# One maximum for two tiles of h, hidden tiles made in pairs, and a new order of the step lists

## The chip, the cores and the metric

The kernel runs on one core of a Trainium2 chip. The metric is the device time of one execution in microseconds (us), as a median of several runs. The core's engines are named as in the profile: PE (TensorE, matrix products), DVE (VectorE), ACT (ScalarE), POOL (GpSimd), and SP, which issues the transfers.

## The reference

The input x has 32 images of 96 channels and 56 by 56 pixels. Two residual blocks follow each other. The first (cosine clustering) works on quadrants: each image is folded into 2 by 2 quadrants of 784 pixels.

```python
x = x + conv(_ln_c(x))            # per pixel: normalised over the 96 channels
# conv, in each quadrant and each of 8 heads of 48 features:
#   f, v = Wf x + bf, Wv x + bv
#   centres = 4 by 4 average pools of f and v (16 centres)
#   sim = sigmoid(beta + alpha * cosine(centre, token)); only the largest of the 16 is kept per token
#   agg = (sum over tokens of sim * v + pooled v) / (sum of sim + 1); out = sim * agg, then Wp out + bp
t = tokens(x)
t = t + ffn(_ln_t(t))
# ffn: h = t @ sign(W1 - mean).T + b1          (384 hidden features)
#      h = clip(h * 128 / (max|h| + 1e-5), ...)  with one max|h| for every group of 6 images
#      h = gelu(h); y = h @ sign(W2 - mean).T + b2; y is scaled and clipped in the same way by max|y|
```

The images form 5 groups of 6 (24 quadrants), and 2 images (8 quadrants) are left over, to which the second block adds nothing. The maximum max|h| needs all of h of a group before one element of it can be scaled; this is what the change is about.

## The kernel before

For each group there are two passes. In the **first pass** a slot of a software pipeline is run 24 times; in each slot the engines work on four quadrants that are at different stages, named X (layer norm, features of the centres), M (norms of the features, cosine scores), A (sigmoid, maximum, aggregation, residual) and R (second layer norm, h, max|h|). The phases are 4, 3, 2 and 0 quadrants ahead. Each engine has its own list of steps, in `attention`, and it runs the steps of a slot in the order of that list; a step is written (phase, lag, function), where lag 1 means that the step belongs to a quadrant whose lag-0 steps ran in the slot before. The engines wait for each other by semaphores only: `done(engine, name, q)` waits until step `name` is finished for quadrant q, `reached` waits for a count. Nothing else sets an order: an engine that waits holds up everything behind it in its list.

In the **second pass** h is made again for 48 half quadrants, scaled, put through gelu, and multiplied by W2. The change leaves that pass alone.

The lines that matter in a slot of the first pass, in the order of time on PE:

- `sim_back(0)` and `sim_back(1)` (L996) transpose the similarities of A into PSUM banks 4 and 5. ACT copies them to SBUF in `copy_sim(0)` and `copy_sim(1)` (L525). `aggregate` (L1003) overwrites bank 4, and so waits for `copy_sim(0)`.
- ACT writes the normalised tokens nT of R in `normalise("t")` (L457 with nT), 4 and then 3 tiles; PE transposes them in `t_back(0)` and `t_back(1)` (L1033) into banks 6 and 7. ACT makes the fp16 high part in `n_high` (L536), DVE the low part in `n_low` (L761).
- `scores` (L971), then `hidden_tiles` (L1040): h of a quadrant is 6 tiles u = 0..5 of 128 by 392, each made by two matmuls, tile u in bank 6 + u % 2. DVE takes the largest absolute value of each in `h_largest` (L769). A tile waits until the maximum of the tile before the last has been taken, so the two banks alternate.
- `project` (L1013), `x_back(0)` and `x_back(1)` (L911; they transpose what ACT wrote in `normalise("x")`, L457 with xnT, whose factors mo_x come from POOL's `moments`, L373 to L388), `spread` (L1023), `centers` (L919, needs DVE's `pooled`, L653).
- `features` (L963), 7 tiles; ACT squares each in `squares` (L488), DVE sums the squares in `norms` (L678), tiles 0 to 3 and then 4 to 6.
- `to_tokens("t")` (L900 from xbuf) needs DVE's `residual` (L750), for an even quadrant that of the next quadrant too; it writes banks 6 and 7, and so waits for all maxima of the quadrant before.
- DVE's `finish` (L807) adds the second pass's result of the group before to the residual; it runs in all groups but the first.

Of the kernel before, what the change touches and what calls it, by code (L numbers as in the profile page):

```python
# [61 lines left out]
def build(nc, x, Wf, bf, Wv, bv, Wp, bp, alpha, beta, W1, b1, W2, b2, consts, out):  # L62
# [3 lines left out]
    with ctx:  # L66
        def sb(name, shape, dt=f32):
            return ctx.enter_context(nc.sbuf_tensor(name, shape, dt))
# [36 lines left out]


        mo = {s: sb(f"mo_{s}", [TN, 2, 10, T]) for s in "xt"}
        hmax = sb("hmax", [128, GQ * 2 * FC])
        ymax = sb("ymax", [C, GQ * 2])
        gam = sb("gam", [128, 2, 2])  # L110
        ahead = sb("ahead", [128, 1])
# [240 lines left out]
        def _(pool):  # L352
# [67 lines left out]
                return step  # L420

            def attention(g, part):
                return [(A, 0, marks), (X, 1, center_norms), (R, 0, clipped(g, part), FINAL),
                        (R, 0, moments("t", EPS_T), FFN), (X, 0, moments("x", EPS_C)), (X, 0, center_squares)]

            def group(g, part):
                pipeline(pool, g, part, attention(g, part))
# [15 lines left out]
        def _(act):  # L443
# [26 lines left out]
            def copy_x(part):  # L470

                _, _, lo, hi, end = BANKS[part]

                def step(k, q, place, use):
                    done(act, "xn_ps" + end, q)
                    if part == 0:
                        done(act, "s_ps", q - 2)
                    nc.scalar.copy(xn[:, k % 2, lo:hi], bank(part, C + 1, hi - lo))\
                        .then_inc(S["xn_copied" + end], 1)
                return step  # L480
# [103 lines left out]
        def _(dve):  # L584
# [176 lines left out]
                    v.tensor_tensor(low, bank(6 + half, C + 2, hi - lo), high, ALU.subtract).then_inc(S["n_lo" + end], 1)  # L761
                return step

            def h_largest(u0, u1):
                def step(k, q, place, use):
                    for u in range(u0, u1):
                        reached(dve, h_ps, q * (2 * FC) + u + 1)
                        o = hmax[:, bass.ds(place * (2 * FC) + u, 1)]
                        v.tensor_reduce(o, bank(6 + u % 2, 128, HT), AX.X, ALU.max, apply_absolute_value=True)\  # L769
                            .then_inc(h_max, 1)  # L770
                    if u1 == 2 * FC and place == GQ - 1:
                        reached(dve, h_max, (q + 1) * (2 * FC))
# [39 lines left out]
                return step if part == "last" else one  # L812

            def attention(g, part):
                return [(M, 1, cosine), (R, 1, h_largest(2, 3), FFN), (X, 1, pooled), (R, 1, h_largest(3, 4), FFN),
                        (A, 0, maxima), (X, 1, centers), (R, 1, h_largest(4, 6), FFN), (A, 1, residual(0)),
                        (A, 1, residual(1)), (X, 1, center_floor), (R, 0, stats("t", 6, g), FFN), (M, 0, norms(0, TA)),
                        (A, 0, masked), (X, 0, stats("x", 0)), (M, 0, norms(TA, T)), (R, 0, finish(part), FINAL),
                        (M, 0, norm_guess), (A, 0, summed), (M, 0, norm_part), (R, 0, n_low(0), FFN),
                        (M, 0, norm_factors), (R, 0, n_low(1), FFN), (M, 0, norm_inverse),  # L820
                        (R, 0, h_largest(0, 2), FFN), (A, 0, denominators)]
# [35 lines left out]
        def _(pe):  # L857
# [25 lines left out]
            def to_tokens(s, b0, g=0):  # L883

                def step(k, q, place, use):
                    if s == "x":
                        done(pe, "x_side", q)
                        done(pe, "q_done", q - 1)
                    else:
                        done(pe, "t_done", q + 1 - k % 2)  # L890
                        reached(pe, h_max, q * (2 * FC))
# [51 lines left out]
            def end_of_group(g):  # L943
                def step(k, q, place, use):
                    if q == g * GQ + GQ - 1 + X:
                        reached(pe, h_max, (g + 1) * (GQ * 2 * FC) - 1)
                        unread(4)
                return step

# [92 lines left out]
                             start=part == 0, stop=part == 1)  # L1042
                return ins

            def hidden_tiles(u0, u1):
                def step(k, q, place, use):
                    for u in range(u0, u1):
                        if u < 2:
                            done(pe, "n_lo0" if u == 0 else "n_lo", q)
                        if u >= 2:  # L1050
                            reached(pe, h_max, q * (2 * FC) + u - 1)
                        hidden(bank(6 + u % 2, 128, HT), place, u // FC, u % FC).then_inc(h_ps, 1)
                return step

            def attention(g):
                return [(A, 1, project), (X, 1, x_back(0)), (R, 1, hidden_tiles(2, 3), FFN), (X, 1, x_back(1)),
                        (R, 1, hidden_tiles(3, 4), FFN), (A, 1, spread(0)), (R, 1, hidden_tiles(4, 5), FFN),
                        (A, 1, spread(1)), (X, 1, centers), (R, 1, hidden_tiles(5, 6), FFN), (M, 0, features(0, 2)),
                        (X, 1, center_products), (M, 0, features(2, 3)), (R, 0, to_tokens("t", 6, g), FFN),
                        (M, 0, features(3, 4)), (A, 0, marks_back), (X, 1, end_of_group(g), FFN),  # L1060
                        (M, 0, features(4, 5)), (X, 1, q_back), (M, 0, features(5, 6)), (A, 0, find_first),
                        (X, 0, to_tokens("x", 0)), (M, 0, features(6, 7)), (A, 0, sim_back(0)), (A, 0, sim_back(1)),
                        (A, 0, aggregate), (R, 0, t_back(0), FFN), (A, 1, fill(2), FILL), (X, 1, fill(2), FILL),
                        (R, 0, t_back(1), FFN), (M, 0, scores), (R, 0, hidden_tiles(0, 2), FFN)]

            def column_to_row(n, i):

# [12 lines left out]
            def group(g, part):  # L1080
                pipeline(pe, g, part, attention(g))
                def up(k, i, place):
                    reached(pe, b_high, i - 1)
                    for c in range(FC):
                        ins = hidden(bank(3 - 3 * (k % 2) + c, 128, HT), place, k % 2, c)
                    ins.then_inc(bh_ps, 1)
                    if place == 0 and k == 0:
                        row_to_column(2 * g + 1, 0)
                        done(pe, "q_done", g * GQ + (GQ - 1 + X))

                def down(k, i, place):
# [9 lines left out]
                reached(pe, h_max, g * (GQ * 2 * FC) + GQ * 2 * FC)  # L1101
# [30 lines left out]
```

## Time and profile before

| | |
|---|---|
| median of 3 runs | 3002.28 us (3002.17 to 3008.85) |
| the profiled execution | 3013.11 us, its span 3011.3 us |
| mean granted TensorE clock | 0.988 |
| PE busy | 2836.4 us, 94% of the span |
| DVE busy | 2695.2 us, 90% |
| ACT busy | 2246.1 us, 75% |
| POOL busy | 1561.1 us, 52% |

Busy time is a union of an engine's instructions. On PE the ends of matmuls are modelled and neighbours overlap, so that a short wait may not show as idle time; the distance from one start to the next tells more. The first passes take about 440 us each, the second passes some 105 to 110 us each.

### The profile page before, as it was taken

Reading aid. Unit: us, or ns where it says so; the run is one execution under the profiler, and the core shown is the slowest. Engines: PE = TensorE matmul, PEld = TensorE weight load, DVE = VectorE, ACT = ScalarE, POOL = GpSimd, SP = SyncE. Lnnn points to the kernel's source line nnn. Section 1 sums busy time; section 2 is a strip of 40 time slices with the busy share of each in tenths; the row PEclk is TensorE's granted clock in tenths of the full one; section 3 lists DMA queues with packets and bytes.
Section 4 is the critical chain, followed back from the end, with each engine's and each line's share of the span. In section 5 each row is a group of like instructions: output and inputs, shape, how many; then the busy total and the mean of one; then the engine's idle time right before and its main releaser. Section 6 shows DMA issues by size and latency. Waiting matters only on the chain.

```text
span 3011.3 us, 62497 instructions
## 1 busy us (share of the span) xinstructions
PE 2836.4 (94%) x20998; PEld 1931.7 (64%) x20998; DVE 2695.2 (90%) x6308; ACT 2246.1 (75%) x4894; POOL 1561.1 (52%) x2739
## 2 busy tenths in 40 slices
PE   3999999999999999999999999999999999999987
PEld 2666666656666666666666556666665666666555
DVE  3689989899999989999999999999989999998976
ACT  2577777897777779777777987777779777777963
POOL 1344444575555543455555665555543555554854
PEclk9899999999999999999999999999999999999989
DMA  1011111002222210122222002222210222221025
GB/s 45 17 34 34 33 41 34 9 17 66 66 65 66 65 49 1 49 65 66 66 65 58 25 17 65 65 71 73 69 33 3 72 72 66 66 65 50 1 73 153
DMA packets 30930, 154.27 MB, mean 51 GB/s; under 512 B 6483, under 2 KB 6804, under 8 KB 30612
## 3 DMA queue, kind: packets, MB, share of 16 engines
q1 hardware_dynamic: 30612, 150.28, 18.0%
q8 instruction: 169, 2.77, 0.4%
q14 instruction: 149, 1.22, 0.1%
HBM read 75.60 MB, written 74.66 MB: 50 GB/s over the span
## 4 chain that ended last, share of the span: by engine, by line
PE 68%; ACT 15%; POOL 6%; issue 6%; DVE 5%; SPq 0%; DMA 0%; POOLq 0%; DVEq 0%; ACTq 0%
PE ps L963 20%; PE ps L1040 10%; ACT nT L457 9%; PE ps L1023 6%; PE ps L971 6%; PE ps L900 5%; PE ps L911 4%; ACT turns L560 4%; POOL turns L433 4%; PE ps L1096 3%; PE ps L919 3%; PE ps L1033 2%; DVE turns L838 2%; PE ps L1013 2%; PE ps L987 2%
## 5 line engine op out<-in xcount | busy, mean ns | idle before, releaser
L488 ACT ACTIVATE sq<-ps 112x384 f32<-112x384 f32 x896 | 444.8, 497 | 562.5 <-PE ps L963 547.6
L963 PE MATMUL ps<-wfT,xn 97*112 97x384 f32 x1792 | 736.4, 509 | 3.1 <-ACT sq L488 3.1
L1040 PE MATMUL ps<-tok,w1T 98*128 98x392 f16 x2880 | 617.9, 330 | 8.9 <-ACT turns L563 8.7
L396 POOL TENSOR_TENSOR csq<-cbd 96x128 f32<-96x128 f32 x128 | 50.6, 396 | 803.9 <-DVE cbd L662 803.9
L433 POOL CAST turns<-turns 128x392 f16<-128x392 f32 x240 | 319.8, 1346 | 205.1 <-ACT turns L560 201.1
L678 DVE TENSOR_REDUCE n<-sq 112x32 f32<-112x1536 f32 (+1 forms) x256 | 395.2, 1544 | 22.5 <-ACT sq L488 22.3
L1040 PEld LDWEIGHTS ps<-tok,w1T 98*128 98x128 f16 x2880 | 277.2, 100 | 182.9 <-issue 52.9
L769 DVE TENSOR_REDUCE hmax<-ps 128x1 f32<-128x392 f32 x720 | 380.8, 556 | 3.4
L457 ACT ACTIVATE xnT<-ps,mo_x 112x96 f32<-112x96 f32 x896 | 302.8, 442 | 98.1 <-POOL mo_x L388 98.1
L838 DVE SCALAR_TENSOR_TENSOR turns<-turns 128x1176 f16<-128x1176 f32 x240 | 331.0, 1379 | 0.0
L560 ACT ACTIVATE turns<-ps,scale 128x1176 f32<-128x1176 f32 x240 | 323.2, 1346 | 2.2 <-DVE scale L792 1.1
L963 PEld LDWEIGHTS ps<-wfT,xn 97*112 97x112 f32 x1792 | 272.5, 181 | 79.9 <-ACT sq L488 8.4
L1096 PE MATMUL ps<-turns,w2T 128*96 128x392 f16 x1440 | 288.4, 337 | 23.0 <-DVE turns L838 22.3
L457 ACT ACTIVATE nT<-ps,mo_t 112x96 f32<-112x96 f32 x840 | 284.3, 448 | 0.0
L1003 PE MATMUL ps<-sim,xnT 112*97 112x128 f32 x1792 | 228.1, 280 | 42.5 <-ACT turns L525 42.4
L644 DVE BATCH_NORM_STATS2 st_t<-ps 112x6 f32<-112x96 f32 x840 | 150.3, 251 | 111.1 <-PE ps L900 111.1
L1096 PEld LDWEIGHTS ps<-turns,w2T 128*96 128x96 f16 x1440 | 160.2, 123 | 135.1 <-DVE turns L838 91.7
L1003 PEld LDWEIGHTS ps<-sim,xnT 112*97 112x97 f32 x1792 | 200.6, 165 | 69.4 <-ACT turns L525 69.4
L408 POOL TENSOR_TENSOR eq<-sig,top 112x896 bf16<-112x896 f32 x128 | 219.1, 1712 | 48.4 <-DVE top L722 48.4
L1023 PE MATMUL ps<-turns,aggp 128*96 128x448 f32 (+1 forms) x512 | 219.3, 513 | 2.4 <-ACT aggp L504 1.7
L971 PE MATMUL ps<-Q,xn 97*112 97x128 f32 x1792 | 217.0, 273 | 0.6 <-ACT sq L488 0.6
L971 PEld LDWEIGHTS ps<-Q,xn 97*112 97x112 f32 x1792 | 203.3, 177 | 1.5 <-ACT sq L488 1.2
(140 smaller groups left out, 5859.9 us busy)
## 6 DMA issues: line engine op xcount, KB each, us to landing
xbuf<-in_x SPq DMA_DIRECT2D x64, 588.0 KB, 4.8
out<-xbuf SPq DMA_DIRECT2D x64, 588.0 KB, 6.0
turns<-out SPq DMA_DIRECT2D x60, 588.0 KB, 6.4
out<-turns SPq DMA_DIRECT2D x60, 588.0 KB, 4.4
tok<-in_L_ffn_W SPq DMA_DIRECT2D x2, 142.5 KB
cst<-in_constants SPq DMA_DIRECT2D x1, 195.0 KB
wf<-in_L_conv_Wf SPq DMA_DIRECT2D x1, 144.0 KB
tok<-in_L_conv_Wv SPq DMA_DIRECT2D x1, 144.0 KB
```

Of the source, the lines that this page charges most:

```text
L433: nc.gpsimd.tensor_copy(ghi[:, k % 3, HT:2 * HT], gel[:, k % 3, HT:2 * HT]).then_inc(b_mid, 1)
L457: ins = nc.scalar.activation(dst, bank(b0 + part, TN, C, (t - t0) * C), ACT.Identity, bias=m[:, 9, t:t + 1], scale=m[:, 8, t:t + 1])
L488: nc.scalar.activation(sq[:, t, :], bank(2 + t % 2, TN, D), ACT.Square).then_inc(f_sq, 1)
L560: nc.scalar.activation(gel[:, k % 3, :].rearrange("p (c n) -> p c n", c=FC), ps[:, h:h + 3, 0:HT], ACT.Gelu, scale=scale[:, 0:1]).then_inc ...
L678: ins = v.reduce_sum(n2[:, t0 * HEADS:t1 * HEADS], sq[:, t0:t1, :].rearrange("p t (h d) -> p (t h) d", d=HD), AX.X)
L838: v.scalar_tensor_tensor(glo[:, k % 2, :], gel[:, k % 3, :], QCLIP, ghi[:, k % 3, :], ALU.min, ALU.subtract).then_inc(b_lo, 1)
L963: mm(bank(2 + t % 2, TN, D), xn[:, k % 2, t * TN:(t + 1) * TN], wfT[:, :], start=True, stop=True)\
L971: ins = mm(tile_bank(2, TN, HM, t), xn[:, k % 2, t * TN:(t + 1) * TN], Q[:, k % 2, :], start=True, stop=True)
L1003: ins = mm(bank(4, C + 1, HM), xnT[:, k % 4, t, :], sim[:, k % 2, t * HM:(t + 1) * HM], start=t == 0, stop=t == T - 1)
L1023: mm(bank(4 + part, C, hi - lo), aggp[:, :], simT[:, lo:hi], start=True, stop=True)\
L1040: ins = mm(dst, w1T[:, c * 128:(c + 1) * 128], tok[:, bass.ds(place, 1), part, s * HT:(s + 1) * HT].rearrange("p a n -> p (a n)"), start=p ...
L1096: ins = mm(bank(6 + k % 2, C, HT), w2T[:, c, :], part[:, s, c * HT:(c + 1) * HT], start=n == 0, stop=n == 2 * FC - 1)
```

## The change

Two kinds of edit are made together. First, DVE takes one maximum over both banks (784 values of each partition) where it took two maxima of 392, so that hmax has 3 columns for a quadrant instead of 6; PE makes tiles 2p and 2p + 1 one after the other, in `hidden_pair(p)`, and waits first until the pair before has been read. Second, the lists on PE, DVE, ACT and POOL have a new order.

```diff
-            def h_largest(u0, u1):
+            def h_largest(p):
                 def step(k, q, place, use):
...
+                    reached(dve, h_ps, q * (2 * FC) + 2 * p + 2)
+                    o = hmax[:, bass.ds(place * FC + p, 1)]
+                    v.tensor_reduce(o, ps[:, 6:8, 0:HT], AX.XY, ALU.max, apply_absolute_value=True).then_inc(h_max, 1)
...
-            def hidden_tiles(u0, u1):
+            def hidden_pair(p):
                 def step(k, q, place, use):
-                    for u in range(u0, u1):
+                    reached(pe, h_max, q * FC + p)
+                    for u in range(2 * p, 2 * p + 2):
                         if u < 2:
                             done(pe, "n_lo0" if u == 0 else "n_lo", q)
-                        if u >= 2:
-                            reached(pe, h_max, q * (2 * FC) + u - 1)
                         hidden(bank(6 + u % 2, 128, HT), place, u // FC, u % FC).then_inc(h_ps, 1)
...
-                        (X, 1, q_placed), (M, 0, squares(5, 7)), (A, 0, copy_sim(0)),
...
+                        (M, 0, squares(5, 6)), (A, 0, copy_sim(0)), (M, 0, squares(6, 7)),
```

In the lists of POOL and at the ends of ACT's list, `center_squares` and `copy_x(1)` move from one end to the other with their lag changed, which leaves a steady slot as it was; `fill` steps (idle matmuls of the last, shorter part) move too. The table rows of a steady slot are shown as the program has them. In them the first name is what is written, the second what is read, then the size of the output and the number of equal instructions in a row.

On ACT, from the last squares of a slot to the features' normalisation of the next, before:

```order
L499 COPY Q<-ps 97x128
L488 ACTIVATE sq<-ps 112x384 x2
L525 COPY turns<-ps 128x448
L457 ACTIVATE nT<-ps,mo_t 112x96 x7
L536 CAST tok<-ps 98x448
L536 CAST tok<-ps 98x336
L525 COPY turns<-ps 128x336
L457 ACTIVATE xnT<-ps,mo_x 112x96 x7
```

and now:

```order
L499 COPY Q<-ps 97x128
L488 ACTIVATE sq<-ps 112x384
L525 COPY turns<-ps 128x448
L488 ACTIVATE sq<-ps 112x384
L457 ACTIVATE nT<-ps,mo_t 112x96 x7
L525 COPY turns<-ps 128x336
L536 CAST tok<-ps 98x448
L536 CAST tok<-ps 98x336
L457 ACTIVATE xnT<-ps,mo_x 112x96 x7
```

The last square (tile 6) now stands behind `copy_sim(0)` and ahead of nT, and `copy_sim(1)` stands ahead of the two casts of `n_high`.

On PE, from the aggregate to the second tile of features, before (line numbers of before):

```order
L1003 MATMUL ps<-sim,xnT 97x128 x7
L1033 MATMUL ps<-cst,nT 98x112 x7
L971 MATMUL ps<-Q,xn 112x128 x7
L1040 MATMUL ps<-tok,w1T 128x392 x4
L1013 MATMUL ps<-V,uT 32x97 x8
L911 MATMUL ps<-cst,xnT 97x112 x4
L1040 MATMUL ps<-tok,w1T 128x392 x2
L911 MATMUL ps<-cst,xnT 97x112 x3
L1040 MATMUL ps<-tok,w1T 128x392 x2
L1023 MATMUL ps<-turns,aggp 96x448
L1040 MATMUL ps<-tok,w1T 128x392 x2
L1023 MATMUL ps<-turns,aggp 96x336
```

and now (three lines further up in the file: L1037 is L1040 of before):

```order
L1000 MATMUL ps<-sim,xnT 97x128 x7
L1030 MATMUL ps<-cst,nT 98x112 x7
L968 MATMUL ps<-Q,xn 112x128 x7
L1037 MATMUL ps<-tok,w1T 128x392 x4
L1010 MATMUL ps<-V,uT 32x97 x8
L908 MATMUL ps<-cst,xnT 97x112 x7
L1037 MATMUL ps<-tok,w1T 128x392 x4
L1020 MATMUL ps<-turns,aggp 96x448
L1020 MATMUL ps<-turns,aggp 96x336
L916 MATMUL ps<-cenx,wfT 96x16 x4
L960 MATMUL ps<-wfT,xn 112x384
L1037 MATMUL ps<-tok,w1T 128x392 x4
```

No tile of h stands between the two halves of `x_back` any more; pair 1 follows both, and pair 2 stands between features 0 and 1, where tile 5 stood ahead of feature 0.

On DVE, from the cosine to the residual's end, now (before, single maxima stood behind the cosine and behind `pooled`, and two ahead of both residuals):

```order
L717 TENSOR_TENSOR cosb<-ps,ninv 112x896
L653 TENSOR_REDUCE cenx<-xn 97x16
L768 TENSOR_REDUCE hmax<-ps 128x1
L722 TENSOR_REDUCE top<-sig 112x56
L662 TENSOR_TENSOR cbd<-ps,cst 96x128
L750 SCALAR_TENSOR_TENSOR xbuf<-ps,bpc,xbuf 96x16x28
L768 TENSOR_REDUCE hmax<-ps 128x1
L750 SCALAR_TENSOR_TENSOR xbuf<-ps,bpc,xbuf 96x12x28
```

The second half of the residual, which tells that a quadrant is finished, now stands behind the maximum of pair 2. Further on in the slot `n_low(1)` moves ahead of the three small steps of `norm_factors`.

## Rows read from the trace of the kernel before

**Rows 1.** Window, length, busy us of PE, PEld, DVE, ACT, POOL; 8 and 10 slots.

```profile
255.51:400.68 145.17, 141.37 (x1136) 100.88 (x1136) 130.59 (x345) 108.23 (x265) 67.71 (x152) 1.00 0.12 35
1361.12:1544.90 183.78, 178.72 (x1420) 125.22 (x1420) 170.48 (x441) 135.69 (x331) 100.24 (x200) 1.00 0.24 67
```

**Rows 2.** Chain that ended last, one slot: start, us, what.

```profile
1328.82 0.67 PE ps L1040 x4
...
1341.89 0.40 PE ps L996 x4
...
1342.74 2.38 ACT nT L457 x7
1345.12 0.05 issue
1345.16 0.49 PE ps L1033 x3
```

**Rows 3.** Timeline of ACT, that slot: start us, busy us, instruction, idle before.

```profile
1324.37 2.37 ACT L457 ACTIVATE nT<-ps,mo_t 112x96 f32<-112x96 f32 x7
...
1327.66 0.44 ACT L525 COPY turns<-ps 128x336 f32<-128x336 f32 x1
1328.52 2.36 ACT L457 ACTIVATE xnT<-ps,mo_x 112x96 f32<-112x96 f32 x7 [0.42 <-POOL mo_x L388]
...
1331.50 0.44 ACT L478 COPY xn<-ps 97x336 f32<-97x336 f32 x1
...
1341.93 0.49 ACT L488 ACTIVATE sq<-ps 112x384 f32<-112x384 f32 x1 [1.21 <-PE ps L963]
1342.32 0.53 ACT L525 COPY turns<-ps 128x448 f32<-128x448 f32 x1
```

**Rows 4.** Timeline of PE, that slot.

```profile
1329.97 0.63 PE L911 MATMUL ps<-cst,xnT 112*97 112x112 f32 x4
1330.43 0.50 PE L1040 MATMUL ps<-tok,w1T 98*128 98x392 f16 x2
1330.93 0.53 PE L911 MATMUL ps<-cst,xnT 112*97 112x112 f32 x3
1331.30 0.50 PE L1040 MATMUL ps<-tok,w1T 98*128 98x392 f16 x2
...
1336.82 0.74 PE L900 MATMUL ps<-cst,xbuf 96*112 96x96 f32 x7
```

**Rows 5.** Timeline of DVE, that slot.

```profile
1325.52 1.02 DVE L807 SCALAR_TENSOR_TENSOR turns<-tok,scale,turns 96x784 f32<-96x784 f32 x1
...
1329.19 1.04 DVE L769 TENSOR_REDUCE hmax<-ps 128x1 f32<-128x392 f32 x2
...
1331.97 0.97 DVE L653 TENSOR_REDUCE cenx<-xn 97x16 f32<-97x784 f32 x1 [0.21 <-ACT xn L478]
...
1335.46 1.15 DVE L750 SCALAR_TENSOR_TENSOR xbuf<-ps,bpc,xbuf 96x448 f32<-96x448 f32 x2
...
1342.64 1.33 DVE L678 TENSOR_REDUCE n<-sq 112x24 f32<-112x1152 f32 x1
```

**Rows 6.** Timeline of POOL, a slot of group 0 and that slot of group 2.

```profile
256.99 0.21 POOL L384 TENSOR_TENSOR mo_x<-mo_x 112x7 f32<-112x7 f32 x1
...
1325.50 0.21 POOL L381 TENSOR_TENSOR mo_x<-mo_x 112x7 f32<-112x7 f32 x1
1325.85 0.76 POOL L384 TENSOR_TENSOR mo_x<-mo_x 112x7 f32<-112x7 f32 x1
```

**Rows 7.** Timeline of DVE and POOL in the last part.

```profile
2902.75 3.87 DVE L807 SCALAR_TENSOR_TENSOR turns<-tok,scale,turns 96x784 f32<-96x784 f32 x4
...
2903.93 2.16 POOL L386 TENSOR_TENSOR mo_x<-mo_x,halfpow 112x7 f32<-112x7 f32 x1
```

**Rows 8.** Window, length, POOL's casts (L433) in the second passes of groups 0, 1.

```profile
561.00:671.00 110.00, 83.99 (x48) 1.00 0.01 2
1118.00:1224.00 106.00, 33.89 (x48) 0.98 0.01 2
```

More of the change, by code:

```diff
@@ L107, in build @@
         mo = {s: sb(f"mo_{s}", [TN, 2, 10, T]) for s in "xt"}
-        hmax = sb("hmax", [128, GQ * 2 * FC])
+        hmax = sb("hmax", [128, GQ * FC])
         ymax = sb("ymax", [C, GQ * 2])
@@ L422, in attention @@
             def attention(g, part):
-                return [(A, 0, marks), (X, 1, center_norms), (R, 0, clipped(g, part), FINAL),
-                        (R, 0, moments("t", EPS_T), FFN), (X, 0, moments("x", EPS_C)), (X, 0, center_squares)]
+                return [(X, 1, center_squares), (A, 0, marks), (X, 1, center_norms), (R, 0, clipped(g, part), FINAL),
+                        (R, 0, moments("t", EPS_T), FFN), (X, 0, moments("x", EPS_C))]
             def group(g, part):
@@ L539, in attention @@
             def attention(part):
-                return [(X, 1, copy_x(1)), (A, 0, sigmoid), (M, 0, squares(0, 2)), (X, 0, gather),
-                        (M, 0, squares(2, 4)), (X, 1, q_scaled), (A, 0, copy_eq), (M, 0, squares(4, 5)),
-                        (X, 1, q_placed), (M, 0, squares(5, 7)), (A, 0, copy_sim(0)),
-                        (R, 0, normalise("t", 6, 0), FFN), (R, 0, normalise("t", 6, 1), FFN),
-                        (R, 0, n_high(0, part), FFN), (R, 0, n_high(1, part), FFN), (A, 0, copy_sim(1)),
-                        (X, 0, normalise("x", 0, 0)), (X, 0, normalise("x", 0, 1)), (X, 0, copy_x(0)), (A, 0, shares)]
+                return [(A, 0, sigmoid), (M, 0, squares(0, 2)), (X, 0, gather), (M, 0, squares(2, 4)),
+                        (X, 1, q_scaled), (A, 0, copy_eq), (M, 0, squares(4, 5)), (X, 1, q_placed),
+                        (M, 0, squares(5, 6)), (A, 0, copy_sim(0)), (M, 0, squares(6, 7)),
+                        (R, 0, normalise("t", 6, 0), FFN), (R, 0, normalise("t", 6, 1), FFN), (A, 0, copy_sim(1)),
+                        (R, 0, n_high(0, part), FFN), (R, 0, n_high(1, part), FFN), (X, 0, normalise("x", 0, 0)),
+                        (X, 0, normalise("x", 0, 1)), (X, 0, copy_x(0)), (A, 0, shares), (X, 0, copy_x(1))]
             act.wait_ge(w_loaded, 16 * LOADS)
@@ L762, in n_low @@
                 return step
-            def h_largest(u0, u1):
+            def h_largest(p):
                 def step(k, q, place, use):
-                    for u in range(u0, u1):
[L767 to L772, printed above, removed]
+                    reached(dve, h_ps, q * (2 * FC) + 2 * p + 2)
+                    o = hmax[:, bass.ds(place * FC + p, 1)]
+                    v.tensor_reduce(o, ps[:, 6:8, 0:HT], AX.XY, ALU.max, apply_absolute_value=True).then_inc(h_max, 1)
+                    if p == FC - 1 and place == GQ - 1:
+                        reached(dve, h_max, (q + 1) * FC)
                         largest(hmax[:, :], 0, 128)
@@ L814, in attention @@
             def attention(g, part):
[L815 to L821, printed above, removed]
+                return [(M, 1, cosine), (X, 1, pooled), (R, 1, h_largest(1), FFN), (A, 0, maxima), (X, 1, centers),
+                        (A, 1, residual(0)), (R, 1, h_largest(2), FFN), (A, 1, residual(1)), (X, 1, center_floor),
+                        (R, 0, stats("t", 6, g), FFN), (M, 0, norms(0, TA)), (A, 0, masked), (X, 0, stats("x", 0)),
+                        (M, 0, norms(TA, T)), (R, 0, finish(part), FINAL), (M, 0, norm_guess), (A, 0, summed),
+                        (M, 0, norm_part), (R, 0, n_low(0), FFN), (R, 0, n_low(1), FFN), (M, 0, norm_factors),
+                        (M, 0, norm_inverse), (R, 0, h_largest(0), FFN), (A, 0, denominators)]
             def group(g, part):
@@ L890, in step @@
                         done(pe, "t_done", q + 1 - k % 2)
-                        reached(pe, h_max, q * (2 * FC))
+                        reached(pe, h_max, q * FC)
                         if place == 0 and g > 0:
@@ L945, in step @@
                     if q == g * GQ + GQ - 1 + X:
-                        reached(pe, h_max, (g + 1) * (GQ * 2 * FC) - 1)
+                        reached(pe, h_max, (g + 1) * (GQ * FC))
                         unread(4)
@@ L1055, in attention @@
             def attention(g):
-                return [(A, 1, project), (X, 1, x_back(0)), (R, 1, hidden_tiles(2, 3), FFN), (X, 1, x_back(1)),
-                        (R, 1, hidden_tiles(3, 4), FFN), (A, 1, spread(0)), (R, 1, hidden_tiles(4, 5), FFN),
-                        (A, 1, spread(1)), (X, 1, centers), (R, 1, hidden_tiles(5, 6), FFN), (M, 0, features(0, 2)),
+                return [(A, 1, fill(2), FILL), (A, 1, project), (X, 1, x_back(0)), (X, 1, x_back(1)),
+                        (R, 1, hidden_pair(1), FFN), (A, 1, spread(0)), (A, 1, spread(1)), (X, 1, centers),
+                        (M, 0, features(0, 1)), (R, 1, hidden_pair(2), FFN), (M, 0, features(1, 2)),
                         (X, 1, center_products), (M, 0, features(2, 3)), (R, 0, to_tokens("t", 6, g), FFN),
-                        (M, 0, features(3, 4)), (A, 0, marks_back), (X, 1, end_of_group(g), FFN),
+                        (M, 0, features(3, 4)), (X, 1, end_of_group(g), FFN), (A, 0, marks_back),
                         (M, 0, features(4, 5)), (X, 1, q_back), (M, 0, features(5, 6)), (A, 0, find_first),
                         (X, 0, to_tokens("x", 0)), (M, 0, features(6, 7)), (A, 0, sim_back(0)), (A, 0, sim_back(1)),
-                        (A, 0, aggregate), (R, 0, t_back(0), FFN), (A, 1, fill(2), FILL), (X, 1, fill(2), FILL),
-                        (R, 0, t_back(1), FFN), (M, 0, scores), (R, 0, hidden_tiles(0, 2), FFN)]
+                        (A, 0, aggregate), (R, 0, t_back(0), FFN), (R, 0, t_back(1), FFN), (M, 0, scores),
+                        (X, 1, fill(2), FILL), (R, 0, hidden_pair(0), FFN)]
             def column_to_row(n, i):
@@ L1098, in down @@
                     ins.then_inc(by_ps, 1)
-                reached(pe, h_max, g * (GQ * 2 * FC) + GQ * 2 * FC)
+                reached(pe, h_max, g * (GQ * FC) + GQ * FC)
                 column_to_row(2 * g + 1, 0)
```

1 line of the change is left out of this document (removed).

## The prediction

> **What bounds the kernel now.** I read the windows of steady stretches first, to get the length of a slot: 8 slots of group 0 take 145.17 us, 18.15 each, and 10 slots of group 2 take 183.78 us, 18.38 each [rows 1]. In both PE is busy for 97% of the time, at full granted clock; DVE for 90 and 93%. There are 120 full slots, 24 in each group, some 2200 of the 3013 us. Then the chain that ended last: the reader is to see that PE's work alone does not close the loop of a slot. It runs over PE to the first half of `sim_back` (L996, end 1342.29), through ACT's copy of it, into ACT's seven nT (1342.74, 2.38 us), and back to PE at 1345.16, where the second half of `t_back` starts 0.05 after the last nT [rows 2]. So when ACT gets to nT decides when PE goes on. Last the timelines of one slot, engine by engine, where I look for what each edit moves and what waits there. All times below are those of the slot that begins near 1324 us, and distances from start to start are used, since neighbours overlap.
>
> **The change, part by part.** *The last square ahead of nT.* Now tile 6's square starts at 1341.93 and `copy_sim(0)` at 1342.32 [rows 3]. The copy gains nothing by going first: its input ends at 1342.29 [rows 2], and it starts 0.03 after that. But the square, which used 1.21 us of waiting [rows 3], now falls between the copy and nT. It costs the 0.39 us from 1341.93 to 1342.32. nT's end moves from 1326.74 to 1327.13, PE's second half of `t_back` from 1326.80 to 1327.18, and everything behind it on PE by 0.39, as PE waited there already.
>
> *Pairs on PE.* The matmuls are the same, so PE's work is the same; 0.335 us for a tile (0.67 for two [rows 2]). Now tile 2 fills a hole: the first half of `x_back` starts at 1329.97, tile 2 at 1330.43, and the second half not before 1330.93, when ACT's xnT (1328.52 + 2.36) is there; the tile needs only 0.335 of these 0.50 [rows 3, 4]. So 0.17 us of waiting is hidden there. After the change PE reaches `x_back` at 1329.95 + 0.39 = 1330.34, needs 0.46 for the first half, 0.37 for the second [rows 4], less some 0.08 for one turn from h to `x_back` saved, and comes to pair 1 at about 1331.09. Before, it came to tile 3 at 1331.30 with one tile less to do. Net: 1331.09 + 0.335 - 1331.30 = +0.13 us. Next is whether xnT is in time. ACT was free 0.42 us before it, waiting for POOL's mo_x [rows 3]. On POOL L384 takes 0.76 us in group 2 and 0.21 in group 0 [rows 6]; group 0 has no `finish` (L807), and in group 2 L384 ends 0.07 after L807 (1325.52 + 1.02) does [rows 5]. I read this as POOL held up by DVE. DVE will come to L807 later (next), so mo_x comes 0.55 earlier and xnT starts when ACT is there, between 1328.1 and 1328.5 (the slack of 0.42 takes up the 0.39). Its second half is then done by 1330.5 to 1330.9, and PE wants it at 1330.80.
>
> *DVE's maxima.* One maximum of 784 values instead of two of 392. The trace has none from both banks. From above: twice a single, 1.04 for two in a row plus their overlap, 1.11; from below: two in a row, 1.04 less the overlap, some 0.94. I take 0.97, that of `pooled`, which reduces 784 values over two axes [rows 5]. It saves DVE about 0.06 us a pair, 0.2 a slot, which is worth nothing by itself: DVE has idle time. The place of the maxima matters more.
>
> *DVE's chain.* The sums of tiles 4 to 6 (L678, 1342.64) wait for the late square: 1342.32 + 0.42 + 0.49 + 0.03 = 1343.26, 0.62 later [rows 3, 5]. Behind it stand L807, the norm's small steps and `n_low`; with the second `n_low` ahead of three small steps, 0.13 more, the first maximum moves from 1329.19 to 1329.94, and with it the cosine, by 0.68 after the shorter maximum. PE makes pair 0 at 1329.04 and needs only `n_low`, which is out by then. `pooled` waits for ACT's last copy of xn, now 1331.50 to 1331.94 [rows 3]. That copy follows two others on ACT, of which the first waits for `x_back`'s first half, now 0.37 later; I get its end at 1332.21, `pooled` 1332.24 to 1333.21, PE's `centers` at 1333.26. PE would be there at 1333.12. So +0.14, and the slot is at +0.27. From the start of `pooled` to the end of the residual DVE now needs 4.64 us (1331.97 to 1335.46 + 1.15) with three single maxima in it [rows 5]; two pairs in their place make it 4.97, so the residual ends at 1332.24 + 4.97 = 1337.21. For even quadrants PE's `to_tokens("t")` needs it: at 1337.27, where PE would be at 1336.82 + 0.27 = 1337.09 [rows 4]. So +0.45 for even quadrants and +0.27 for odd ones, 0.36 in the mean. From there to the next aggregate the lists are as before, up to the copy.
>
> *Group 0* has no L807, so POOL gives nothing back and PE has no hole at `x_back`: there the same walk gives +0.42 and +0.59, mean 0.50.
>
> *The rest at nothing.* `copy_sim(1)` ahead of `n_high` fills a wait of ACT's and is needed only by `project`, behind pair 0; without that cover it would cost its 0.44 [rows 3]. The changed lags of `center_squares` and `copy_x(1)` leave a steady slot as it was. At the end of a group the last pair's maximum is longer, and the scaling waits for the slot's rest, some 0.4 us in each group, 2 in all.
>
> **Sum.** 96 slots at 0.36 = 34.6; 24 at 0.50 = 12; ends 2: +48.6 us. The profiled execution took 3013.11, 10.8 us over the median of 3002.28; POOL's casts in the second pass run in two rhythms, 84 and 34 us in all, and the pass takes some 4 us more in the first, in this execution groups 0, 2 and 4 (two of the five passes: [rows 8]). That accounts for most of the difference and is not of the change, so I add the sum to the median: **3051 us**, 1.6% slower. A pair's maximum at 1.11 instead of 0.97 would put 0.28 more on even quadrants, 13 us.
>
> **The rivals.** *Only PE's own loop counts* (DVE's waits at `centers` and `to_tokens` do not come): +0.13 in groups 1 to 4, +0.31 in group 0, together 20 us: 3022. It needs `pooled` 0.14 and the residual 0.2 us earlier than I get them; my sums are no better than 0.1 each. Chance 0.13.
>
> *L807 holds POOL up again, at a worse place.* By my walk L807 starts at 1326.15 and POOL's power (L386), one step behind L384, at 1326.13. Should L807 be first by enough, the power runs only after 1327.17, 0.5 later than now (L384's end 1326.61 [rows 6]), xnT starts at 1329.0 and PE's second half of `x_back` at 1331.4: some +0.7 a slot, 96 x 0.7 + 14 = 81: 3083. For it: in the last part the power stretched to 2.16 us when it began inside L807s [rows 7]. Against: L381 starts 0.02 before L807 in each of these slots and keeps its 0.21 [rows 5, 6]. Chance 0.17.
>
> *The power holds L807 up.* If POOL's power, being first, kept DVE out until it ends near 1327.6, L807 and all behind it would come 1.5 us later, `n_low` would hold up pair 0, and pair 0's maximum pair 1: about +1.5 a slot, 158 us: 3160. Against it: in the last part four L807s run in 3.87 us, at their common pace, while one power lies across them [rows 7]. Chance 0.03. The Trainium skill (SBUF — State Buffer, section "SBUF: two separate sides") says that VectorE with two SBUF inputs and GpSimd share a pair of ports, and that whichever starts first keeps it for the whole instruction. For L384 the trace agrees, it ends 0.07 us after L807 [rows 5, 6]; for the power it does not [rows 7].
>
> *Faster.* The end of `sim_back` is modelled. Should the copy have waited for the square and not for PE, it would start up to 0.39 earlier by going first, nT would keep its time, and PE would save the 0.17 and 0.08 at `x_back`: 0.25 x 96 = 24, 2978. It decides once the copy starts 0.15 earlier. Against it: a distance of 0.03 from PE's end to the copy's start leaves no room. Chance 0.04.
>
> *No difference*, by an error of mine that takes the square off the chain: chance 0.05.
>
> **The numbers.** My walk, 3035 to 3065, has 0.58. The range leaves out the faster case, the unchanged one and the power's: 3020 to 3088. A change of 0.3%, 9 us, is about what the measurement of this kernel can tell. Faster 0.04, same 0.06 (of the loop-only case a little lies here too), slower 0.90.
>
> **What would show it.** Right: slots of 18.65 to 18.85 us in turn; the last square directly ahead of nT; PE's wait before the second half of `t_back` 0.4 longer; L384 back at 0.21 in all groups and xnT no more waiting for mo_x; DVE waiting some 0.6 before the second L678; maxima of 0.97. Wrong: slots of 18.4 or less, or a copy that starts well before 0.03 after `sim_back`; POOL's power or L807 stretched beyond 1.5 and 1.02; waits for `h_max` on PE ahead of a pair, which by this walk has 0.2 us to spare at pair 1 (maximum of pair 0 ends at 1330.91) and 0.5 at pair 2.

## The result and the profile after

The changed kernel takes **3046.32 us** (median of 4 runs, 3044.95 to 3052.39) where the kernel before takes 3002.23 in the same comparison: the ratio is 1.0145 with a 95% interval of 1.0126 to 1.0165, so it is 44 us slower. The forecast was 3051, between 3020 and 3088.

Two slots of group 0 and two of group 2, as windows that run from the start of one aggregate to that of the second next (window, length, busy us of PE, PEld, DVE, ACT, POOL):

```profile
309.32:346.65 37.33, 35.84 (x284) 24.70 (x284) 32.64 (x80) 26.79 (x67) 16.88 (x39) 1.00 0.12 34
1357.75:1395.08 37.33, 35.85 (x284) 24.69 (x284) 33.99 (x82) 26.91 (x67) 19.02 (x41) 1.00 0.24 66
```

A slot is 18.67 us in the mean now, and as long in group 0, which has no `finish`, as in the others; before it was 18.15 and 18.38 [rows 1]. PE has the same 284 matmuls in two slots as before, so the time is added waiting, not work. Part of the waiting is counted as busy: two slots of group 0 had 35.34 us of PE before and have 35.84 now, two of group 2 had 35.74 and have 35.85 [rows 1]. The chain that ended last (start, us, what), one slot:

```profile
1357.59 0.50 ACT sq L488
1358.09 2.27 ACT nT L457 x7
...
1360.40 0.49 PE ps L1030 x3
...
1375.37 0.40 PE ps L993 x4
1375.77 0.02 issue
1375.79 0.03 ACT turns L525
```

The loop is that of before [rows 2] with one link more: the late square (L488) stands between ACT's copy and nT. The copy itself starts 0.02 us after the end of `sim_back` (1375.77), as it did (0.03); going first gave it nothing. The timelines of the engines in that slot (start, busy us, instruction, idle before), PE first:

```profile
1357.75 1.77 PE L1000 MATMUL ps<-sim,xnT 112*97 112x128 f32 x14 [0.34 <-ACT turns L525]
1359.43 0.59 PE L1030 MATMUL ps<-cst,nT 112*98 112x112 f32 x4
1360.40 0.49 PE L1030 MATMUL ps<-cst,nT 112*98 112x112 f32 x3 [0.38 <-ACT nT L457]
...
1363.49 0.91 PE L908 MATMUL ps<-cst,xnT 112*97 112x112 f32 x7
1364.24 0.83 PE L1037 MATMUL ps<-tok,w1T 98*128 98x392 f16 x4
1364.98 1.56 PE L1020 MATMUL ps<-turns,aggp 128*96 128x448 f32 x4
...
1369.05 0.28 PE L924 MATMUL ps<-cst,csq 96*128 96x1 f32 x2
```

The second half of `t_back` starts 2.65 us after the aggregate, where it started 2.27 after it (1326.80 - 1324.53). The halves of `x_back` (L908) run in one go, with no wait between them. DVE, ACT and POOL:

```profile
1358.12 1.35 DVE L678 TENSOR_REDUCE n<-sq 112x24 f32<-112x1152 f32 x1 [0.55 <-ACT sq L488]
1359.39 1.02 DVE L805 SCALAR_TENSOR_TENSOR turns<-tok,scale,turns 96x784 f32<-96x784 f32 x1
...
1363.19 0.97 DVE L768 TENSOR_REDUCE hmax<-ps 128x1 f32<-128x784 f32 x1
...
1365.29 0.97 DVE L653 TENSOR_REDUCE cenx<-xn 97x16 f32<-97x784 f32 x1
```

```profile
1357.59 0.50 ACT L488 ACTIVATE sq<-ps 112x384 f32<-112x384 f32 x1
...
1360.19 0.49 ACT L525 COPY turns<-ps 128x336 f32<-128x336 f32 x1
1360.51 0.94 ACT L536 CAST tok<-ps 98x448 f16<-98x448 f32 x2
1361.27 2.46 ACT L457 ACTIVATE xnT<-ps,mo_x 112x96 f32<-112x96 f32 x7
...
1364.58 0.35 ACT L504 ACTIVATE aggp<-ps,rden 128x96 f32<-128x96 f32 x1
```

```profile
1359.06 0.21 POOL L384 TENSOR_TENSOR mo_x<-mo_x 112x7 f32<-112x7 f32 x1
1359.35 1.50 POOL L386 TENSOR_TENSOR mo_x<-mo_x,halfpow 112x7 f32<-112x7 f32 x1
```

The reader is to see three things that follow from each other. DVE waits 0.55 us for the late square; `finish` (L805 here) therefore starts at 1359.39, 0.04 us behind POOL's power, and L384 is back at 0.21 us from 0.76 [rows 6]; and xnT starts without a wait for mo_x, where ACT waited 0.42 us [rows 3].

### The profile page after: what moved, and what is told of

The parts are those of the page before. It is cut to its first block, busy times and chain, and to the rows that moved or that the text cites. A ratio compares the mean times of both kernels' runs of the same rounds, so it can differ in the third digit from the quotient of the medians.

```text
span 3044.6 us, 62256 instructions
## 1 busy us (share of the span) xinstructions
PE 2843.7 (93%) x20998; PEld 1906.9 (63%) x20998; DVE 2683.7 (88%) x5948; ACT 2226.6 (73%) x4894; POOL 1458.8 (48%) x2739
## 4 chain that ended last, share of the span: by engine, by line
PE 74%; ACT 13%; DVE 4%; issue 4%; POOL 3%; SPq 0%; DMA 0%; DVEq 0%; POOLq 0%; ACTq 0%
PE ps L960 20%; PE ps L1037 13%; ACT nT L457 9%; PE ps L1020 6%; PE ps L1092 6%; PE ps L968 6%; PE ps L897 5%; PE ps L908 3%; PE ps L916 3%; POOL turns L433 2%; ACT sq L488 2%; PE ps L1030 2%; PE ps L1010 2%; PE ps L993 2%; PE ps L984 2%
## 5 line engine op out<-in xcount | busy, mean ns | idle before, releaser
L960 PE MATMUL ps<-wfT,xn 97*112 97x384 f32 x1792 | 758.8, 511 | 3.1 <-ACT sq L488 3.1
L488 ACT ACTIVATE sq<-ps 112x384 f32<-112x384 f32 x896 | 446.1, 499 | 412.9 <-PE ps L960 408.8
L1037 PE MATMUL ps<-tok,w1T 98*128 98x392 f16 x2880 | 579.7, 330 | 9.0 <-ACT turns L563 8.7
L1037 PEld LDWEIGHTS ps<-tok,w1T 98*128 98x128 f16 x2880 | 273.2, 98 | 202.3 <-issue 28.3
L433 POOL CAST turns<-turns 128x392 f16<-128x392 f32 x240 | 271.2, 1139 | 252.4 <-ACT turns L560 244.3
L457 ACT ACTIVATE xnT<-ps,mo_x 112x96 f32<-112x96 f32 x896 | 313.3, 520 | 52.5 <-POOL mo_x L388 52.5
L768 DVE TENSOR_REDUCE hmax<-ps 128x1 f32<-128x784 f32 x360 | 347.1, 964 | 0.5
L560 ACT ACTIVATE turns<-ps,scale 128x1176 f32<-128x1176 f32 x240 | 337.9, 1408 | 2.4 <-DVE scale L790 1.1
L960 PEld LDWEIGHTS ps<-wfT,xn 97*112 97x112 f32 x1792 | 262.1, 180 | 44.8 <-ACT sq L488 8.3
L525 ACT COPY turns<-ps 128x448 f32<-128x448 f32 (+1 forms) x256 | 130.3, 509 | 207.7 <-PE ps L993 207.6
L1020 PE MATMUL ps<-turns,aggp 128*96 128x448 f32 (+1 forms) x512 | 203.3, 521 | 4.5 <-ACT aggp L504 4.3
```

What stands on the lines that cost most here:

```text
L433: nc.gpsimd.tensor_copy(ghi[:, k % 3, HT:2 * HT], gel[:, k % 3, HT:2 * HT]).then_inc(b_mid, 1)
L457: ins = nc.scalar.activation(dst, bank(b0 + part, TN, C, (t - t0) * C), ACT.Identity, bias=m[:, 9, t:t + 1], scale=m[:, 8, t:t + 1])
L488: nc.scalar.activation(sq[:, t, :], bank(2 + t % 2, TN, D), ACT.Square).then_inc(f_sq, 1)
L560: nc.scalar.activation(gel[:, k % 3, :].rearrange("p (c n) -> p c n", c=FC), ps[:, h:h + 3, 0:HT], ACT.Gelu, scale=scale[:, 0:1]).then_inc ...
L768: v.tensor_reduce(o, ps[:, 6:8, 0:HT], AX.XY, ALU.max, apply_absolute_value=True).then_inc(h_max, 1)
L960: mm(bank(2 + t % 2, TN, D), xn[:, k % 2, t * TN:(t + 1) * TN], wfT[:, :], start=True, stop=True)\
```

## Experiments

The table gives, for every kernel that ran, the distance between neighbouring aggregates (starts of the PE line that reads sim and xnT) in its profile: two values where even and odd slots differ. It is that of most slots; in the changed kernel, for one, one or two slots of a group are 0.2 to 0.45 us longer, and a group's first distance can differ.

| kernel | group 0 | groups 1 to 4 |
|---|---|---|
| before | 18.15 | 18.38 |
| changed | 18.63, 18.71 | 18.63, 18.71 |
| sq_back | 18.25, 18.33 | 18.72 |
| sq_late | 18.54 | 18.71 |
| two_max | 18.67, 18.84 | 18.67, 18.84 |
| fin_late | 18.15 | 18.88 |
| pairs_only | 18.37 | 18.68 |
| fin_early | 18.16 | 18.16 |
| back_early | 18.25, 18.33 | 18.28, 18.33 |

The first four experiments ran on a chip where the kernel before took 3010.25 us, the last four on one where it took 3006.05; ratios are to these.

**sq_back**, the changed kernel with the square put back:

```diff
-                        (M, 0, squares(5, 6)), (A, 0, copy_sim(0)), (M, 0, squares(6, 7)),
+                        (M, 0, squares(5, 7)), (A, 0, copy_sim(0)),
```

> The changed kernel with one edit undone: ACT's last square stands ahead of the copy of the similarities again. Theory A (the late square costs 0.39 us on the loop through nT, and in groups 1 to 4 it also moves finish (L805 here) off POOL's L384, which gives part of it back): PE's second half of t_back starts 2.27 us after the aggregate instead of 2.65 in all groups. In group 0 the slot falls from 18.67 to about 18.3. In groups 1 to 4 finish lies over POOL's L384 again (0.76 instead of 0.21), the second half of x_back waits for xnT until 6.40 us after the aggregate with no tile of h to fill the hole, and the slot becomes 18.8, longer than the changed kernel's 18.67. Sum: 24 x -0.37 + 96 x +0.15, about 3050 us. Theory B (the square alone is the loss, POOL and finish do not matter): 18.3 in all groups, about 3002 us. Theory C (the loss sits in the pairs, not in the square): slots as in the changed kernel, 3046 us in both kinds of group.

Measured 3039.10 us, ratio 1.0105 (1.0081 to 1.0128). Theory A, in both kinds of group: 18.29 in group 0, but 18.72 in the others, no shorter than the changed kernel's 18.67. The size of the second is 0.08 under A's 18.8, and the whole is no slower than the changed kernel (1.0145), where A's sum had it 4 us slower. One slot of group 2 (ACT, then POOL and DVE, then PE):

```profile
1406.68 2.37 ACT L457 ACTIVATE xnT<-ps,mo_x 112x96 f32<-112x96 f32 x7 [0.65 <-POOL mo_x L388]
```

```profile
1404.03 0.76 POOL L384 TENSOR_TENSOR mo_x<-mo_x 112x7 f32<-112x7 f32 x1
```

```profile
1403.70 1.02 DVE L805 SCALAR_TENSOR_TENSOR turns<-tok,scale,turns 96x784 f32<-96x784 f32 x1
```

```profile
1402.71 1.77 PE L1000 MATMUL ps<-sim,xnT 112*97 112x128 f32 x14 [0.33 <-ACT turns L525]
...
1408.13 0.62 PE L908 MATMUL ps<-cst,xnT 112*97 112x112 f32 x4
1409.10 0.53 PE L908 MATMUL ps<-cst,xnT 112*97 112x112 f32 x3 [0.34 <-ACT xnT L457]
1409.47 0.83 PE L1037 MATMUL ps<-tok,w1T 98*128 98x392 f16 x4
```

With the square early, `finish` lies over L384 again, xnT is late, and PE stands idle between the halves of `x_back`, with no tile of h there. The second half starts 6.39 us after the aggregate, as it did before (1330.93 - 1324.53 = 6.40), but one tile of h less is done by then, and the slot is longer than before by such a tile's time (0.34 us; 0.335 for a tile).

**sq_late**, the kernel before with the square's move alone:

```diff
-                        (X, 1, q_placed), (M, 0, squares(5, 7)), (A, 0, copy_sim(0)),
+                        (X, 1, q_placed), (M, 0, squares(5, 6)), (A, 0, copy_sim(0)), (M, 0, squares(6, 7)),
```

> The kernel before with one edit alone: ACT's last square behind the copy of the similarities. Theory A: the second half of t_back 0.39 later. Group 0: slots of 18.15 + 0.39 = 18.54. Groups 1 to 4: finish moves 0.6 later and off L384 (0.21 instead of 0.76), xnT comes no later than before, and the second half of x_back gives 0.17 us back: slots of 18.55 to 18.6. Sum 24 x 0.39 + 96 x 0.2, about 3030 us. Theory B: 18.54 and 18.76, about 3048 us. Theory C: no change, 3002 us.

Measured 3048.55 us, ratio 1.0138 (1.012 to 1.0157). Group 0 is at 18.54, theory A to the hundredth; the others are at 18.71, 0.11 over A's upper end and 0.05 under B. By the number that is nearer B, but B's mechanism is not what the trace has: L384 did fall to 0.21. What A had left out shows on ACT:

```profile
1455.91 0.87 ACT L536 CAST tok<-ps 98x448 f16<-98x448 f32 x2 [0.15 <-DVE turns L807]
```

`n_high` waits for `finish` of the quadrant (`done(act, "final", q - GQ)`), since it overwrites what finish reads, and finish is 0.6 us later. On PE the four matmuls of tiles 0 and 1 then take longer, since tile 1 has to wait:

```profile
1457.67 1.00 PE L1040 MATMUL ps<-tok,w1T 98*128 98x392 f16 x4
1458.61 0.54 PE L1013 MATMUL ps<-V,uT 97*32 97x97 f32 x16
```

They were 0.83 in the kernel before the change and are again in the changed one, where `copy_sim(1)` stands ahead of `n_high` and fills that wait. The 0.17 is also the whole difference between 18.71 and group 0's 18.54: by this, the late square alone, without the wait, would leave a slot of groups 1 to 4 at about 18.54.

**two_max**, the changed kernel with two maxima for a pair (and `hmax` with six columns for a quadrant again):

```diff
-                    v.tensor_reduce(o, ps[:, 6:8, 0:HT], AX.XY, ALU.max, apply_absolute_value=True).then_inc(h_max, 1)
+                    for u in range(2):
+                        o = hmax[:, bass.ds(place * (2 * FC) + 2 * p + u, 1)]
+                        ins = v.tensor_reduce(o, bank(6 + u, 128, HT), AX.X, ALU.max, apply_absolute_value=True)
+                    ins.then_inc(h_max, 1)
...
```

> The changed kernel with the order and the pairs kept, but with two maxima of 392 values, one behind the other, in place of one of 784. If the merged maximum as such is worth what its length says (0.06 us a pair on DVE, off the path but for the residual of even quadrants): odd slots unchanged at 18.63, even ones longer by up to 0.12, in all 0 to +8 us on 3046. If the merged maximum were the source of the loss: faster than 3046 by more than 10 us.

Measured 3061.56 us, ratio 1.0178 (1.0159 to 1.0196). The merged maximum as such is a gain: without it the slots are 0.04 and 0.13 us longer, some 10 us in 120 slots. The expectation missed by a little in both: its bound of 0.12 for one kind of slot is passed by 0.01, its "unchanged" for the other is 0.04 off. The merge is not the loss.

**fin_late**, the kernel before with finish behind `norm_part`:

```diff
-                        (A, 0, masked), (X, 0, stats("x", 0)), (M, 0, norms(TA, T)), (R, 0, finish(part), FINAL),
-                        (M, 0, norm_guess), (A, 0, summed), (M, 0, norm_part), (R, 0, n_low(0), FFN),
+                        (A, 0, masked), (X, 0, stats("x", 0)), (M, 0, norms(TA, T)), (M, 0, norm_guess), (M, 0, norm_part),
+                        (R, 0, finish(part), FINAL), (A, 0, summed), (R, 0, n_low(0), FFN),
```

> The kernel before with finish (L807) behind norm_part instead of ahead of norm_guess on DVE, some 0.9 us later, so that it begins behind the start of POOL's power. Theory A (finish over L384 delays mo_x, xnT and the second half of x_back, which is the whole difference of 0.23 us between slots of group 0 and of the others): L384 0.21 in all groups, slots of groups 1 to 4 fall from 18.38 to 18.15 to 18.2, 96 x -0.2 = -19 us, about 2983 us: faster than both kernels. If finish only costs its own DVE time: no change, 3002 us. If the power then stretches or holds finish up: L386 over 1.6 or L807 over 1.1 us, and no gain.

Measured 3051.98 us, ratio 1.0148 (1.0126 to 1.0171): a miss for every theory. L384 fell to 0.21 and the power kept its 1.48, as A said, but the slot grew to 18.88:

```profile
1470.48 0.87 ACT L536 CAST tok<-ps 98x448 f16<-98x448 f32 x2 [0.95 <-DVE turns L807]
```

It is the same wait, now 0.95 us. So neither place is free for finish: earlier it meets POOL's L384, later ACT's `n_high`.

**fin_early** takes it out of that squeeze, in the kernel before. `when` keeps a group's first quadrant and the last part at the old places (True), and takes the others to the new ones (False):

```diff
-                return [(A, 0, marks), (X, 1, center_norms), (R, 0, clipped(g, part), FINAL),
-                        (R, 0, moments("t", EPS_T), FFN), (X, 0, moments("x", EPS_C)), (X, 0, center_squares)]
+                return [(R, 0, when(False, part, clipped(g, part)), FINAL), (X, 1, center_squares), (A, 0, marks),
+                        (X, 1, center_norms), (R, 0, when(True, part, clipped(g, part)), FINAL),
...
-                        (A, 1, residual(1)), (X, 1, center_floor), (R, 0, stats("t", 6, g), FFN), (M, 0, norms(0, TA)),
+                        (A, 1, residual(1)), (X, 1, center_floor), (R, 0, when(False, part, finish(part)), FINAL), (R, 0, stats("t", 6, g), FFN), (M, 0, norms(0, TA)),
...
```

> The kernel before, with finish (L807) in DVE's idle 0.9 us ahead of the statistics of t, and POOL's clipping, on which it waits, at the head of POOL's list, where POOL idles; a group's first quadrant and the last part keep the old places. Neither L384 nor ACT's n_high (which waits for finish, as finish behind norm_part showed: 0.95 us of ACT idle) meets it there. Theory A (finish over L384 is the whole difference between slots of group 0 and the others): 18.15 in all groups, 92 slots x -0.23 = -21 us on the kernel before, faster than both kernels; POOL's L402 of the centres stretches instead and has 0.4 us to spare. Rival: finish's 1 us of DVE time is itself the difference, or L402 now delays q_scaled: 18.3 or more, no gain.

Measured **2984.02 us**, ratio 0.9926 (0.9903 to 0.9948): faster than both kernels, 18.16 in all groups. POOL's L384 (L391 here) and its power for the centres, DVE's finish (L815) and ACT's xnT (L465):

```profile
1339.70 0.21 POOL L391 TENSOR_TENSOR mo_x<-mo_x 112x7 f32<-112x7 f32 x1
...
1350.33 1.28 POOL L409 TENSOR_TENSOR cinv<-cn,halfpow 128x1 f32<-128x1 f32 x1
```

```profile
1350.16 1.02 DVE L815 SCALAR_TENSOR_TENSOR turns<-tok,scale,turns 96x784 f32<-96x784 f32 x1
```

```profile
1341.84 2.38 ACT L465 ACTIVATE xnT<-ps,mo_x 112x96 f32<-112x96 f32 x7
```

L384 is at 0.21, and xnT waits for mo_x no more. Finish now holds up POOL's power for the centres, which starts 0.17 us behind it and takes 1.28 us instead of 0.55, and nobody waits for that. POOL's clipping moved together with finish and was not moved alone. But with the new places in use a slot is as long as one of group 0, which has neither step, so the two cost almost nothing there (18.16 and 18.15).

**back_early** is sq_back with the same two moves:

> The changed kernel with the last square ahead of the copy again, and finish and the clipping moved as in the other run. Theory A: with finish off L384, the slot of group 0 of that variant (18.25 and 18.33) holds in all groups: some 45 us under the changed kernel, 0 to 8 us under the kernel before, and 15 us over the kernel before with finish moved, since two tiles in one go leave PE without a tile between the halves of x_back. Rival (the pairs and the new order are worth something once the square and finish are out of the way): 18.15 or less in all groups.

Measured 2994.33 us, ratio 0.9971 (0.9951 to 0.9991): slots of 18.28 and 18.33 in groups 1 to 4, close to the expected 18.25 and 18.33, and some 10 us over fin_early where 15 were expected. With the square and finish out of the way the pairs and the rest of the new order still cost 0.12 to 0.17 us a slot.

**pairs_only**, the kernel before with the pairs alone (the lists, cut to what changes; `h_largest` and `hidden_pair` as in the changed kernel):

```diff
-                return [(A, 1, project), (X, 1, x_back(0)), (R, 1, hidden_tiles(2, 3), FFN), (X, 1, x_back(1)),
-                        (R, 1, hidden_tiles(3, 4), FFN), (A, 1, spread(0)), (R, 1, hidden_tiles(4, 5), FFN),
-                        (A, 1, spread(1)), (X, 1, centers), (R, 1, hidden_tiles(5, 6), FFN), (M, 0, features(0, 2)),
+                return [(A, 1, project), (X, 1, x_back(0)), (X, 1, x_back(1)),
+                        (R, 1, hidden_pair(1), FFN), (A, 1, spread(0)),
+                        (A, 1, spread(1)), (X, 1, centers), (R, 1, hidden_pair(2), FFN), (M, 0, features(0, 2)),
```

> The kernel before with the first edit alone: pairs on PE and one maximum for a pair, pair 1 where tile 3 stood and pair 2 where tile 5 stood, all other steps in the order of before. Theory A: no tile stands between the halves of x_back, so PE waits there for xnT: slots of groups 1 to 4 about 18.7, of group 0 about 18.25: 96 x 0.33 + 24 x 0.1 = +34 us on the kernel before. Rival (the merged maximum relieves DVE, and the order alone is at fault): 3002 us or less on a chip where the kernel before takes 3002.

Measured 3048.28 us, ratio 1.0143 (1.01 to 1.0187). Groups 1 to 4 are at 18.68, as theory A has it: the pairs alone cost there what the whole change costs. ACT's xnT waits for mo_x as in the kernel before, and PE for xnT, with no tile between the halves:

```profile
1333.47 2.37 ACT L457 ACTIVATE xnT<-ps,mo_x 112x96 f32<-112x96 f32 x7 [0.42 <-POOL mo_x L388]
```

```profile
1335.89 0.53 PE L909 MATMUL ps<-cst,xnT 112*97 112x112 f32 x3 [0.34 <-ACT xnT L457]
```

Group 0 is at 18.37, 0.12 over the expectation; there PE and DVE show a second wait:

```profile
240.53 0.78 PE L917 MATMUL ps<-cenx,wfT 97*96 97x16 f32 x8
241.35 0.84 PE L1038 MATMUL ps<-tok,w1T 98*128 98x392 f16 x4
```

```profile
240.32 0.96 DVE L768 TENSOR_REDUCE hmax<-ps 128x1 f32<-128x784 f32 x1
```

Pair 2 comes 0.82 us after `centers`, where tile 5 came 0.62 after it before: the maximum of pair 1 ends at 241.28, and both banks are blocked until then. In the changed kernel a tile of features stands ahead of pair 2, and the trace shows no such wait.

**after_again**, the changed kernel beside these:

> The changed kernel itself, beside the others on their chip: slots of 18.63 and 18.71 in turn in all groups, 1.2 to 1.65% over the kernel before by its interval of the first comparison; any other slot would say that the slots differ between chips.

Measured 3048.74 us, ratio 1.0137 (1.01 to 1.0173), slots of 18.63 and 18.71, as in the first comparison.

## Why the prediction was right, point by point

*The last square: right in its place and size.* PE's second half of `t_back` moved from 2.27 to 2.65 us after the aggregate, 0.38 where 0.39 was forecast, and alone in group 0 the move costs exactly 18.54 - 18.15 = 0.39. The copy gained nothing. But the prediction let this one edit carry most of the loss in all groups, and there the runs correct it. In groups 1 to 4 either edit alone costs as much as both: undone, the square brings nothing (18.72), because its lateness is also what takes finish off L384; the pairs alone cost 0.30 (18.68), because finish delays xnT and no tile fills PE's wait for it; and the square alone costs 0.33 (18.71), 0.17 of it by the wait of `n_high` that the changed kernel does not have.

These numbers do not add up to the changed kernel's 0.29, but those of group 0 do. There the square costs 0.39 (sq_late), the pairs and the rest 0.14 (18.29 in sq_back), together 0.53 for a measured 0.52. The changed kernel's slots are the same in all groups, so groups 1 to 4 pay this 0.52 too, and get 0.23 back: so much had finish cost them in the kernel before (18.38 - 18.15), where it lay over L384. It leaves 0.29. fin_early gets the 0.22 back by itself, without the 0.52.

*What comes back at `x_back`: right, 0.27 of the 0.39 for a forecast 0.26.* Pair 1 starts 6.49 us after the aggregate, 0.07 sooner than in the walk (1331.09 - 1324.53 = 6.56), and `spread` 7.23 after it; the walk, with 0.67 for the pair, has 7.23 too, and before it was 7.11. The 0.07 was lost again, since it is 0.74 us from pair 1 to `spread`: PE's weight load for `spread` waits for ACT's aggp (L504), which ends at 1364.93.

```profile
1364.98 0.24 PEld L1020 LDWEIGHTS ps<-turns,aggp 128*96 128x96 f32 x2 [0.31 <-ACT aggp L504]
```

*`pooled` and `centers`: forecast +0.14, measured 0, and the right sum is luck.* `pooled` starts 7.54 us after the aggregate; the walk had 7.71 (1332.24 - 1324.53), since ACT's copies of xn came sooner. So `centers` comes straight behind `spread`. In the place of this wait PE takes 0.14 more from `spread` to `center_products` (L924, before L927), 4.07 us instead of 3.93 with the same matmuls:

```profile
1331.64 0.95 PE L1023 MATMUL ps<-turns,aggp 128*96 128x448 f32 x2
...
1335.57 0.28 PE L927 MATMUL ps<-cst,csq 96*128 96x1 f32 x2
```

The walk had nothing for that. The largest part is some 0.07 at the new turn from features to pair 2 (1367.02 to 1367.73, where a tile of features took 0.65 before); why it takes that long was not tested. The two errors cancel: the shorter slot is at +0.25 (18.63 instead of 18.38) for a forecast of +0.27.

*The residual in every second slot: right, but 0.08 for a forecast 0.18.* In the slot that is 18.71 long, the residual's second half ends at 1388.90 and the transposes start at 1388.96:

```profile
1388.35 0.55 DVE L750 SCALAR_TENSOR_TENSOR xbuf<-ps,bpc,xbuf 96x336 f32<-96x336 f32 x1
```

```profile
1388.96 0.79 PE L897 MATMUL ps<-cst,xbuf 96*112 96x96 f32 x7
```

*The maximum.* 0.97 forecast, 0.964 in the mean of 360.

*Finish and POOL's power.* The walk put the power 0.02 us ahead of finish; in most slots it is 0.04 ahead, and neither is held up (1.50 and 1.02). So the rival at +0.7 fell for the reason given, and the one at +1.5 with it, by which the power would have kept finish out for its whole time. It was a near thing: the first rival's mechanism is there in two of the 96 slots, where POOL is 0.3 late (why was not looked into), finish is 0.25 ahead of the power, and the slot is 19.08 instead of 18.63, +0.45. One of them, POOL, DVE and ACT:

```profile
1284.51 2.11 POOL L386 TENSOR_TENSOR mo_x<-mo_x,halfpow 112x7 f32<-112x7 f32 x1
```

```profile
1284.26 1.02 DVE L805 SCALAR_TENSOR_TENSOR turns<-tok,scale,turns 96x784 f32<-96x784 f32 x1
```

```profile
1286.94 2.37 ACT L457 ACTIVATE xnT<-ps,mo_x 112x96 f32<-112x96 f32 x7 [0.62 <-POOL mo_x L388]
```

*Group 0 and the sum.* Forecast +0.50 a slot there and +0.36 in the others; measured +0.52 and +0.29. 24 x 0.52 + 96 x 0.29 = 40 of the 44 us. The rest was not taken apart; besides the few longer slots it holds the groups' ends and second passes, which differ by some 4 us from one to the next in either kernel.

*What was missed.* The prediction counted `copy_sim(1)` ahead of `n_high` among the edits at nothing, as it "fills a wait of ACT's", and did not say which. It covers the wait of `n_high` for finish, which has no place in the walk, and which sq_late and fin_late showed at 0.15 and 0.95 us. That finish came off L384 was in the walk; that without the late square it would go back, and the pairs then cost as much as the whole change, was not.

## What to carry to other kernels

An instruction put into idle time just ahead of a loop's critical link costs its whole issue time, however idle its engine is elsewhere: follow what stands behind it, not the engine's share. A tile between two halves of another step may be there as a filler; whoever merges tiles should ask what then fills the wait. And undo an edit both in the stretches that have a second cause and in those that do not (here group 0): in the first kind the true cause of one half looks innocent.

## What the runs showed of the hardware

DVE's finish, which reads two tiles in SBUF, holds up a POOL instruction that starts 0.33 us into it until it ends, and POOL's ends 0.07 us after that (L384, 0.76 instead of 0.21). The power for the centres, which starts 0.17 into it, takes 1.28 instead of 0.55. POOL's power that starts 0.04 us ahead of finish runs on beside it, 1.50 us, and doesn't hold DVE up either.

Two slots of other groups show where it turns, the first of the changed kernel, the second of sq_late (POOL and DVE of each):

```profile
2366.08 1.49 POOL L386 TENSOR_TENSOR mo_x<-mo_x,halfpow 112x7 f32<-112x7 f32 x1
```

```profile
2366.06 1.05 DVE L805 SCALAR_TENSOR_TENSOR turns<-tok,scale,turns 96x784 f32<-96x784 f32 x1
```

```profile
1811.00 2.34 POOL L386 TENSOR_TENSOR mo_x<-mo_x,halfpow 112x7 f32<-112x7 f32 x1
```

```profile
1810.97 1.02 DVE L807 SCALAR_TENSOR_TENSOR turns<-tok,scale,turns 96x784 f32<-96x784 f32 x1
```

With the power 0.02 us behind finish, finish is 0.03 longer and the power as long as ever; with the power 0.03 behind, it is the power that waits, and takes 2.34. A hundredth of a us or so in the order of two starts thus decides over 0.85 us.

The Trainium skill (SBUF — State Buffer, section "SBUF: two separate sides") has an exclusive lock that whichever starts first keeps for the whole instruction. The rows agree for the POOL instructions held up behind finish (0.76 and 2.34 us), and disagree for the power ahead of it, beside which finish keeps its 1.02 us.
